# Four consecutive tokens per partition, and w_qkv requested from ScalarE's queue, in an eight-core attention and expert kernel

## The diff under test

Tokens are laid out so that token 4 p + t is in partition p, tile t, for x, adj and the output. A tile's columns are then tokens t, t + 4, ..., and the mask is read from adj with its keys in the same order. The three parts of w_qkv are requested from ACT's stream ahead of its first step. The variance plus epsilon is made by DVE, and POOL takes one power for each root; the second normalisation's two roots have semaphores of their own. The small b_next is requested before w_sq. The four lists of steps are in a new order.

```diff
-            x_d = x.rearrange("b (t p) d -> b p t d", p=P)
-            adj_d = adj.rearrange("b (t p) k -> b p t k", p=P)
-            out_d = out.rearrange("b (t p) d -> b p t d", p=P)
-            wqkv_d = w_qkv.rearrange("(c p) n -> p c n", p=P)
+            x_d = x.rearrange("b (p t) d -> b p t d", t=QT)
+            adj_d = adj.rearrange("b (p t) k -> b p t k", t=QT)
+            out_d = out.rearrange("b (p t) d -> b p t d", t=QT)
...
             load_x(0)
-            load_wqkv(0)
-            load_wqkv(1)
-            load_wqkv(2)
             sp.dma_start(adj_words[:, 0], adj_d[0]).then_inc(adj_in[0], 16)
             load_x(1)
             sp.dma_start(cols[:], columns).then_inc(cols_in, 16)
+            sp.dma_start(bnext_f32[:], b_next).then_inc(bnext_in, 16)
             sp.dma_start(w_raw_sq, w_sq.rearrange("w (c p) n -> p w c n", p=P)).then_inc(wsq_in, 16)
             sp.dma_start(bo_rows[:], b_o.partition_broadcast(P)).then_inc(bo_in, 16)
-            sp.dma_start(bnext_f32[:], b_next).then_inc(bnext_in, 16)
             sp.dma_start(adj_words[:, 1], adj_d[1]).then_inc(adj_in[1], 16)
...
+            wqkv_d = w_qkv.rearrange("(c p) n -> p c n", p=P)
+            for i in range(3):
+                part = wqkv_part(i)
+                act.dma_start(w_raw_qkv[:, :, part], wqkv_d[:, :, part]).then_inc(wqkv_in[i], 16)
             for kind, b, j in ACT_ORDER:
...
                 last.then_inc(moments_done[which], 1)
+                tt = slice(HALF * u, HALF * (u + 1))
+                variance = moments[:, 2 * b + which, tt, 1]
+                wait_alone(dve, moments_done[which], at(2, b, u), dve_passed)
+                last = V.tensor_scalar(var_eps[:, 2 * b + which, 0, tt], variance, EPS, None, ALU.add)
+                if which == LN2:
+                    last = V.tensor_scalar(var_eps[:, 2 * b + which, 1, tt], variance, 1.0 + EPS, EPS * EPS, ALU.mult, ALU.add)
+                last.then_inc(eps_done[which], 1)
...
-            def reciprocal_roots(b, u, which):
+            def reciprocal_root(b, u, which, part, done):
...
                 pool.wait_ge(eps_done[which], at(2, b, u))
-                G.tensor_tensor(rstd[:, 2 * b + which, 0:parts, tt], var_eps[:, 2 * b + which, 0:parts, tt], minus_half[:, 0:parts, tt],
-                                ALU.pow).then_inc(rstd_done[which], 1)
+                G.tensor_tensor(rstd[:, 2 * b + which, part, tt], var_eps[:, 2 * b + which, part, tt], minus_half[:, part, tt],
+                                ALU.pow).then_inc(done, 1)
...
             def x1_roots(b, u):
-                reciprocal_roots(b, u, LN2)
+                reciprocal_root(b, u, LN2, 1, n_rstd_done)
+                reciprocal_root(b, u, LN2, 0, y_rstd_done)
...
-                    G.tensor_scalar(mask[:, b, t, :], adj_u8[:, b, t, :], -1.0, -MASKED, ALU.add,
+                    G.tensor_scalar(mask[:, b, t, :].rearrange("p (s k) -> p s k", s=QT),
+                                    adj_u8[:, b, t, :].rearrange("p (k s) -> p s k", s=QT), -1.0, -MASKED, ALU.add,
                                     ALU.mult).then_inc(mask_done, 1)
```

The starts of POOL's and ACT's lists:

```diff
 POOL_ORDER = [
-    ('roots1', 0, 0), ('roots1', 0, 1), ('masks', 0, 0), ('roots1', 1, 0), ('roots1', 1, 1), ('divide', 0, 0),
-    ('fc1', 0, 0), ('divide', 0, 1), ('divide', 0, 2), ('fc1', 0, 1), ('fc1', 0, 2), ('divide', 0, 3),
+    ('roots1', 0, 0), ('roots1', 0, 1), ('masks', 0, 0), ('roots1', 1, 0), ('divide', 0, 0), ('divide', 0, 1),
+    ('divide', 0, 2), ('roots1', 1, 1), ('fc1', 0, 0), ('divide', 0, 3), ('divide', 0, 4), ('divide', 0, 5),
...
 ACT_ORDER = [
     ('wqkv', 0, 0), ('x', 0, 0), ('wqkv', 0, 1), ('x', 0, 1), ('wqkv', 0, 2), ('k', 0, 0),
-    ('q', 0, 0), ('exp', 0, 0), ('q', 0, 1), ('v', 0, 0), ('bnext', 0, 0), ('exp', 0, 1),
+    ('q', 0, 0), ('q', 0, 1), ('wsq', 0, 0), ('exp', 0, 0), ('k', 0, 1), ('wsq', 0, 2),
```

More of the change, by code:

```diff
@@ L38 @@
     ('xT', 0, 0), ('warm', 0, 0), ('warm', 0, 0), ('warm', 0, 0), ('xT', 0, 1), ('warm', 0, 0),
[L39 to L48, removed]
@@ L49 @@
-    ('nT', 0, 0), ('nT', 0, 1), ('turn', 1, 8), ('values', 1, 0), ('yT', 0, 0), ('yT', 0, 1),
-    ('attn', 0, 0), ('attn', 0, 1), ('scores', 1, 7), ('values', 1, 1), ('turn', 1, 9), ('turn', 1, 10),
+    ('warm', 0, 0), ('qk', 0, 0), ('qk', 0, 2), ('scores', 0, 0), ('qk', 0, 3), ('scores', 0, 1),
+    ('v', 0, 0), ('scores', 0, 2), ('turn', 0, 0), ('turn', 0, 1), ('xT', 1, 0), ('scores', 0, 3),
+    ('turn', 0, 2), ('v', 0, 1), ('scores', 0, 4), ('turn', 0, 3), ('xT', 1, 1), ('scores', 0, 5),
@@ new lines @@
+    ('turn', 0, 4), ('turn', 0, 5), ('qk', 1, 0), ('scores', 0, 6), ('turn', 0, 6), ('turn', 0, 7),
+    ('qk', 1, 1), ('values', 0, 0), ('scores', 0, 7), ('turn', 0, 8), ('turn', 0, 9), ('values', 0, 1),
+    ('scores', 1, 0), ('turn', 0, 10), ('qk', 1, 2), ('scores', 1, 1), ('turn', 0, 11), ('turn', 0, 12),
+    ('qk', 1, 3), ('turn', 0, 13), ('turn', 0, 14), ('scores', 1, 2), ('turn', 0, 15), ('values', 0, 2),
+    ('turn', 1, 0), ('scores', 1, 3), ('values', 0, 3), ('turn', 1, 1), ('scores', 1, 4), ('turn', 1, 2),
@@ L51 @@
+    ('v', 1, 0), ('scores', 1, 5), ('turn', 1, 3), ('turn', 1, 4), ('wo', 0, 0), ('turn', 1, 5),
+    ('wo', 0, 1), ('v', 1, 1), ('turn', 1, 6), ('shift', 0, 0), ('scores', 1, 6), ('turn', 1, 7),
+    ('values', 1, 0), ('nT', 0, 0), ('nT', 0, 1), ('scores', 1, 7), ('yT', 0, 0), ('turn', 1, 8),
+    ('yT', 0, 1), ('attn', 0, 0), ('attn', 0, 1), ('values', 1, 1), ('turn', 1, 9), ('turn', 1, 10),
     ('fc1', 0, 0), ('turn', 1, 11), ('turn', 1, 12), ('fc1', 0, 1), ('fc1', 0, 2), ('turn', 1, 13),
     ('turn', 1, 14), ('fc1', 0, 3), ('turn', 1, 15), ('values', 1, 2), ('fc1', 0, 4), ('fc2', 0, 0),
[10 rows of a table removed]
[10 rows of a table added]
@@ L84 @@
-    ('o', 1, 0), ('split', 1, 15), ('second', 1, 2), ('hidden', 0, 2), ('hidden', 0, 3), ('second', 1, 3),
-    ('o', 1, 1), ('hidden', 0, 4), ('hidden', 0, 5), ('hidden', 0, 6), ('hidden', 0, 7), ('n', 1, 0),
+    ('q', 0, 0), ('q', 0, 1), ('wsq', 0, 0), ('exp', 0, 0), ('k', 0, 1), ('wsq', 0, 2),
+    ('exp', 0, 1), ('exp', 0, 2), ('exp', 0, 3), ('split', 0, 0), ('v', 0, 0), ('x', 1, 0),
+    ('exp', 0, 4), ('split', 0, 1), ('exp', 0, 5), ('exp', 0, 6), ('exp', 0, 7), ('split', 0, 2),
+    ('wattn', 0, 0), ('split', 0, 3), ('v', 0, 1), ('x', 1, 1), ('exp', 0, 8), ('split', 0, 4),
@@ new lines @@
+    ('exp', 0, 9), ('split', 0, 5), ('exp', 0, 10), ('split', 0, 6), ('q', 1, 0), ('exp', 0, 11),
+    ('exp', 0, 12), ('split', 0, 7), ('second', 0, 0), ('exp', 0, 13), ('split', 0, 8), ('k', 1, 0),
+    ('exp', 0, 14), ('exp', 0, 15), ('split', 0, 9), ('second', 0, 1), ('split', 0, 10), ('exp', 1, 0),
+    ('q', 1, 1), ('exp', 1, 1), ('split', 0, 11), ('split', 0, 12), ('exp', 1, 2), ('o', 0, 0),
+    ('split', 0, 13), ('split', 0, 14), ('k', 1, 1), ('exp', 1, 3), ('split', 0, 15), ('second', 0, 2),
@@ new lines @@
+    ('exp', 1, 4), ('split', 1, 0), ('exp', 1, 5), ('exp', 1, 6), ('second', 0, 3), ('exp', 1, 7),
+    ('split', 1, 1), ('o', 0, 1), ('split', 1, 2), ('v', 1, 0), ('exp', 1, 8), ('split', 1, 3),
+    ('split', 1, 4), ('split', 1, 5), ('v', 1, 1), ('exp', 1, 9), ('split', 1, 6), ('split', 1, 7),
+    ('exp', 1, 10), ('exp', 1, 11), ('exp', 1, 12), ('n', 0, 0), ('n', 0, 1), ('yT', 0, 0),
+    ('split', 1, 8), ('second', 1, 0), ('exp', 1, 13), ('yT', 0, 1), ('exp', 1, 14), ('a', 0, 0),
+    ('a', 0, 1), ('split', 1, 9), ('split', 1, 10), ('exp', 1, 15), ('second', 1, 1), ('split', 1, 11),
@@ L86 @@
+    ('split', 1, 12), ('hidden', 0, 0), ('split', 1, 13), ('split', 1, 14), ('o', 1, 0), ('hidden', 0, 1),
+    ('split', 1, 15), ('second', 1, 2), ('hidden', 0, 2), ('hidden', 0, 3), ('second', 1, 3), ('o', 1, 1),
+    ('hidden', 0, 4), ('hidden', 0, 5), ('hidden', 0, 6), ('hidden', 0, 7), ('bnext', 0, 0), ('n', 1, 0),
     ('n', 1, 1), ('yT', 1, 0), ('yT', 1, 1), ('a', 1, 0), ('a', 1, 1), ('y2', 0, 0),
-    ('hidden', 1, 0), ('hidden', 1, 1), ('hidden', 1, 2), ('hidden', 1, 3), ('y2', 0, 1), ('hidden', 1, 4),
@@ L88 @@
-    ('hidden', 1, 5), ('hidden', 1, 6), ('z', 0, 0), ('hidden', 1, 7), ('z', 0, 1), ('z', 0, 2),
+    ('y2', 0, 1), ('hidden', 1, 0), ('hidden', 1, 1), ('hidden', 1, 2), ('hidden', 1, 3), ('z', 0, 0),
+    ('hidden', 1, 4), ('z', 0, 1), ('z', 0, 2), ('hidden', 1, 5), ('hidden', 1, 6), ('hidden', 1, 7),
     ('y2', 1, 0), ('z', 0, 3), ('y2', 1, 1), ('z', 1, 0), ('z', 1, 1), ('z', 1, 2),
@@ L93 @@
     ('stats1', 0, 0), ('stats1', 0, 1), ('normx', 0, 0), ('normx', 0, 1), ('wqkv', 0, 0), ('x', 0, 0),
[L94 to L117, removed]
@@ L118 @@
-    ('add', 1, 3), ('h', 0, 4), ('h', 0, 5), ('residual', 1, 0), ('stats2', 1, 0), ('residual', 1, 1),
-    ('stats2', 1, 1), ('h', 0, 6), ('normy', 1, 0), ('normn', 1, 0), ('normn', 1, 1), ('normy', 1, 1),
[3 rows of a table removed]
-    ('result', 0, 0), ('y2', 1, 0), ('result', 0, 1), ('y2', 1, 1), ('result', 0, 2), ('result', 0, 3),
+    ('wqkv', 0, 1), ('x', 0, 1), ('stats1', 1, 0), ('k', 0, 0), ('q', 0, 0), ('normx', 1, 0),
```

(57 more changed lines are left out.)

10 lines of the change are left out of this document (2 added, 8 removed), and 27 rows, old and new, of tables (DVE_ORDER, PE_ORDER).

## The program it belongs to

```python
def reference(x, adj, ...):
    # attention: 4 heads of 64, masked by adj[b, query, key]
    n = _layernorm(x)
    q, k, v = split_heads(n @ Wq), split_heads(n @ Wk), split_heads(n @ Wv)
    sim = where(adj[:, None], einsum('bhid,bhjd->bhij', q, k) * 64 ** -0.5, -max)
    x = x + merge_heads(softmax(sim) @ v) @ Wo + bo
    # feed-forward: normalised twice, one expert per batch group
    n1 = _layernorm(x)
    normed = _layernorm(n1) * ln_g + ln_b
    x_attn = normed @ attn_w.T + attn_b + n1
    h = gelu(x_attn @ fc1_w[e].T + fc1_b[e])          # 256 -> 1024
    y = h @ fc2_w[e].T + fc2_b[e]                     # 1024 -> 256
    return x + gelu(y @ next_w.T + next_b)
```

## Baseline

| what | before |
|---|---|
| median of 3 runs | 152.59 us (152.3 to 153.19) |
| the profiled execution | 152.99 us, its slowest core's span 151.3 us |
| spans of the 8 cores | 147.1 to 151.3 us |
| PE busy | 142.3 us (94%) |
| weight load of PE busy | 111.1 us (73%) |
| DVE busy | 103.6 us (69%) |
| ACT busy | 94.7 us (63%) |
| POOL busy | 64.8 us (43%) |
| DMA | 6510 packets, 6.58 MB, 6242 of them under 2 KB |

### One profiled run, no edit

The page is one execution under the profiler, slowest core; times in us unless marked ns, Lnnn a source line. Parts: engine busy times, 40 slices in busy tenths (PEclk is TensorE's granted clock), DMA queues, the critical chain, the costliest instruction groups (busy, mean ns, idle before and its releaser), DMA issues.

```text
span 151.3 us, 2439 instructions; the slowest of 8 cores (147.1 to 151.3 us)
## 1 busy us (share of the span) xinstructions
PE 142.3 (94%) x796; PEld 111.1 (73%) x796; DVE 103.6 (69%) x260; ACT 94.7 (63%) x190; POOL 64.8 (43%) x93
## 2 busy tenths in 40 slices
...
GB/s 140 196 270 214 212 121 0 0 0 0 4 256 25 0 0 2 4 0 0 0 0 4 0 0 0 0 2 4 2 0 0 0 0 4 0 0 0 35 41 202
DMA packets 6510, 6.58 MB, mean 44 GB/s; under 512 B 481, under 2 KB 6242, under 8 KB 6498
## 3 DMA queue, kind: packets, MB, share of 16 engines
...
## 4 chain that ended last, share of the span: by engine, by line
PE 73%; DMA 11%; DVE 9%; issue 2%; POOL 2%; ACT 1%; SPq 1%; DVEq 0%
PE work_ps L422 26%; PE pT_ps L542 8%; PE score_ps L598 7%; PE pT_ps L598 7%; DMA w_raw<-in_w_fc 7%; PE score_ps L531 6%; PE o_ps L556 5%; PE o_ps L557 5%; DMA w_raw<-in_w_qkv 4%; PE work_ps L615 3%; PE work_ps L439 2%; DVE xT_lo L813 2%; PE work_ps L618 1%; DVE probs L898 1%; DVE wqkv_split L813 1%
## 5 line engine op out<-in xcount | busy, mean ns | idle before, releaser
L1044 POOL TENSOR_SCALAR probs<-probs,inv_total 128x512 f32<-128x512 f32 x32 | 21.9, 694 | 15.0 <-DVE inv_total L906 14.9
L695 ACT ACTIVATE probs<-probs,shift 128x512 f32<-128x512 f32 x32 | 22.9, 720 | 4.2 <-DVE shift L898 4.1
L813 DVE TENSOR_TENSOR pT_lo<-pT_ps,pT_hi 128x512 fp32r<-128x512 f32 x32 | 21.6, 681 | 4.7 <-ACT pT_hi L651 4.5
L898 DVE CUSTOM_DVE_ANT_0 probs<-score_ps,mask 128x512 f32<-128x512 f32 x32 | 21.2, 682 | 4.5 <-PE score_ps L531 4.2
L813 DVE TENSOR_TENSOR wqkv_split<-hid,qk 128x512 fp32r<-128x512 f32 x16 | 11.0, 688 | 16.4 <-ACT qk L651 16.3
L651 ACT ACTIVATE pT_hi<-pT_ps 128x512 fp32r<-128x512 f32 x32 | 18.4, 594 | 5.7 <-PE pT_ps L542 4.6
L542 PE MATMUL pT_ps<-ident,probs 128*128 128x128 f32 x128 | 18.8, 282 | 3.2 <-POOL probs L1044 2.6
L542 PEld LDWEIGHTS pT_ps<-ident,probs 128*128 128x128 f32 x128 | 14.6, 143 | 8.5 <-POOL probs L1044 4.6
L766 ACT ACTIVATE hid<-work_ps,cols 128x512 f32<-128x512 f32 x16 | 11.0, 685 | 10.9 <-PE work_ps L422 10.6
L531 PE MATMUL score_ps<-qk 64*128 64x512 f32 x96 | 16.0, 439 | 0.6 <-DVE shift L898 0.5
L556 PE MATMUL o_ps<-pT_hi,v_cat 128*128 128x512 f32 x32 | 13.3, 415 | 0.2 <-DVE o_f L927 0.2
...
## 6 DMA issues: line engine op xcount, KB each, us to landing
...
```

The source lines that it names most:

```text
L695: A(probs[:, i, :], probs[:, i, :], ACT.Exp, bias=shift[:, i:i + 1], scale=-1.0, accum_out=total[:, i:i + 1]).then_inc(exp_done, 1)
L813: V.tensor_tensor(dst, src, f32(hi), ALU.subtract).then_inc(done, 1)
L898: V.tensor_tensor_reduce(out=probs[:, i, :], in0=score_ps[g % 2][:], in1=mask[:, b, t, :], scale=-SCALE, scalar=3.0e38, op0=ALU.add, op1=A ...
L1044: G.tensor_scalar(probs[:, i, :], probs[:, i, :], inv_total[:, i:i + 1], 1.0, ALU.mult, ALU.mult).then_inc(probs_done["pool"], 1)
```

## On the chip

New time over old: 1.0071, so slower.

| | before | after |
|---|---|---|
| median | 152.59 us (17 runs, 151.51 to 154.64) | 153.74 us (17 runs, 152.70 to 155.63) |
| ratio to before | | 1.0071, 95% interval 1.0037 to 1.0105 |
| the profiled execution | 152.99 us | 154.85 us |
| spans of the 8 cores in it | 147.1 to 151.3 us | 148.3 to 153.1 us |

The kernel became 0.7% slower; 148.4 us was forecast.

A forecast was written before the change was run, and what follows sets the result against it. TensorE, busy 94% of the span, was taken to set the end. From 152.6 us, less 2.3 (idle), 1.7 (clock) and 0.5 (start), came 148.1; plus 0.3 for new waits, 148.4 us, range 146.5 to 151.2.

The forecast's parts named there:

- the one for the start: At the start, ScalarE waits until 7.59 us for w_qkv's first part; requested at about 0.8 us, it comes 0.5 us earlier.
- The hole between 18 and 25 us: TensorE idles 2.8 us there in the slowest core, waiting behind GpSimd's first fc1 conversion; 2.3 us counted as removed.
- The new order of GpSimd: Three divisions, not one, before GpSimd's first fc1 step, so a late transfer holds up less; no size of its own.
- the fc1 weights would land earlier: Longer runs of x and adj, and three requests fewer in SP's stream, bring fc1 earlier; no size of its own.
- The slow clock: After the 18 to 25 us stretch, granted clock 0.66 for 5 us costs about 1.7 us; all counted as removed.
- The layout: Four tokens per partition lengthen the runs of x and adj, helping fc1 weights land earlier; no size of its own.
- The 0.3 us for small new waits of the new order: Added to the forecast sum for small new waits from the reordered steps: 0.3 us.
- The strongest way to a slower kernel: GpSimd's mask from bytes four apart takes twice 0.66 us a tile, delaying masks and divisions 2.6 us per batch: 154 us.

## Afterwards

### Why the prediction was wrong

**The main cause.** Requesting w_qkv from ACT's queue at 0.79 us puts it beside x, which SP requests at the same moment, and x then lands late. VectorE's statistics of the second half of x, its first step on that half, started at 5.8 to 7.7 us in the eight cores instead of 4.6 to 5.6, and TensorE's first score products at 16.6 us in the mean instead of 14.4, in the slowest core at 19.7. With w_qkv put back on SP behind x, and all else as changed, the kernel took 0.987 of the time before (0.980 to 0.994), against 1.0071 with the request from ACT (1.0037 to 1.0105): 1.0071 / 0.987 = 1.020, some 3.1 us, give or take 1. The mean start was then 15.0 us. Holding w_qkv back on ACT until x had landed brought the statistics of x to 3.6 to 4.2 us for the first half and 5.1 to 6.4 for the second, though at the price of a w_qkv in use only at 12.2 us or later and of a kernel of 159.1 us. Holding adj and all behind it back instead left the second half of x at 5.7 to 8.1 us and took 152.68 us, 1.000 of before (0.996 to 1.004). So w_qkv is the main part of the 3.1 us; a share of some 1 us may belong to adj and the second x, which move up when w_qkv leaves SP's stream, and that is not settled.

**The step that failed** is the one for the start: w_qkv, "requested at about 0.8 us, beside x, it should come some 0.5 us earlier, since x and the normalisation hold the first products too", for a gain of 0.5 us. w_qkv did come earlier, by 0.8 us in the slowest cores and by 1.8 us in the mean (5.5 instead of 7.3 us), and that was worth nothing, since the path now went through x. I named x as the other thing that holds the first products and then gave it no price for sharing the transfers' bandwidth. A number for that could be read in the trace before: the statistics of all 512 KB of x could start by 4.63 us, from a request at 0.8 us, and from 6 to 10 us, with the queue full, the DMA engines of core 5 were busy 95% at 277 GB/s (the last three columns: clock, share, GB/s):

```profile
6.00:10.00 4.00, 3.75 (x22) 2.26 (x21) 3.18 (x7) 2.41 (x5) 0.91 (x2) 1.00 0.95 277
```

At that rate the 768 KB of w_qkv are 2.8 us of transfer, and half of them ahead of x's last bytes are 1.4 us. That estimate, a loss instead of a gain of 0.5 us, is near the 1.6 us that the request from ACT cost in the mean start (16.6 against 15.0 us). It does not give the 4.5 us of the slowest core (19.7 against 15.2 us), part of which is slow clock.

The Trainium skill has the rule on its page "DMA: Bandwidth & Descriptors", in the section "Rules for kernel authors": spreading transfers over several issuing engines does not add bandwidth, because all of them run on the same 16 DMA engines and interleave. The section "Queues, rings and completion order" of that page of the Trainium skill adds that each DMA engine takes turns between the queues. The runs agree that the two share: on one queue x came ahead of w_qkv (first statistics at 3.5 to 4.6 us), on two both moved together (4.0 to 5.2 us for x, and w_qkv earlier). They do not show equal shares, as the w_qkv requested late from ACT, told of at the end, got less than half.

**The hole between 18 and 25 us**, where TensorE waited for GpSimd and GpSimd for the fc1 weights, was forecast to go, and it went: TensorE's time from the first scores to its last product is 129.9 us in all cores, where it was 129.2 to 133.7. Two reasons had been given, and only one held. The new order of GpSimd, three divisions ahead of the first fc1 step, held: GpSimd never waited for these weights. The other, that the fc1 weights would land earlier, failed in the changed kernel: VectorE's new list splits the last part of w_qkv so late that fc1 was requested at 16.1 to 20.9 us instead of 11.3 to 12.1 and landed at 20.9 to 25.7 us instead of 19.6 to 22.2. The prediction had not looked at what releases that request. The size fits the slowest core alone, 3.8 us where 4.0 were counted (2.3 of idle time and 1.7 of clock), and the mean over the cores is only 131.1 - 129.9 = 1.2 us. The term was read from the core that was slowest before; a fault at the start hits other cores, and the slowest of eight counts again.

**The slow clock**, 1.7 us, was counted as removed. It moved: in the slowest core after, TensorE stood still 2.77 us waiting for x, and the granted clock was 0.60 and 0.55 in the two stretches of 4 us behind it. With ten more warm-up products that core kept its full clock and took 151.3 us instead of 153.1, but the kernel only went from a ratio of 1.007 to 1.003, with intervals that overlap. And five of the 15 executions of the changed kernel behind its ratio had no core with a mean clock below 0.995; they took 152.7 to 153.3 us, no less than the kernel before. So late data is the larger part of the loss, though the extra products cost something themselves and the exact share is not measured.

**The layout**, to which only an earlier landing of fc1 was credited, is what carries the gain, and by itself it does so in the way that was said. Alone on the kernel before it took 0.979 of the time (149.84 us against 153.18 in the same session), 3.3 us less. The packets went from 6510 to 5230 for the same 6.58 MB, the transfers ahead of fc1 ran faster, fc1 was converted from 19.2 to 20.7 us on instead of 19.6 to 22.3, and TensorE did not lose its clock: 13 of the 14 executions of the kernel before that its ratio is taken against have a core with a mean clock of 0.989 or less, and none of the four with the layout alone. That the longer pieces are what makes the transfers faster fits this, but was not tried apart from the rest of the layout.

**The 0.3 us for small new waits of the new order** was too little. With w_qkv on SP, the kernel with the new lists and with epsilon on VectorE took 0.987 of before, and the one with only the layout 0.979: about 0.8%, 1.3 us, though their intervals (0.980 to 0.994 and 0.972 to 0.985) overlap. The traces say it more plainly: TensorE needs 128.8 us from the first scores to its last product with the old lists where GpSimd does not wait for fc1 (all eight cores with w_qkv from ACT alone, to 129.0, and the best with the layout alone), and 129.9 us with the new. TensorE has two new waits in the trace after, 1.1 us of the scores for VectorE's masking and 0.8 us of the products with the values for the split of v, and has lost one of 0.7 us for GpSimd's divisions, which the layout alone still shows. The step that VectorE took over puts 0.4 us between the two halves of x (1.45 us between their statistics instead of 1.07), but little of it reaches the first scores: their mean is 15.0 us with w_qkv on SP and 14.8 with the layout alone. Which of the reordered steps causes the waits was not tried.

**The strongest way to a slower kernel** named in the prediction, a mask that takes twice as long when it reads bytes four apart, did not happen: a tile took 0.67 to 0.73 us in the mean of each core instead of 0.65 to 0.67, and the layout alone made the kernel faster. The kernel came out slower by a mechanism that was not on the list.

By the ratios: layout -3.3 us, lists and epsilon +1.3 us, the request from ACT +3.1 us, together +1.1 us, as measured (153.74 - 152.59 = 1.15 us). These are steps from one kernel to the next, so they add up by construction, and in another order they have other sizes: on the kernel before, the request from ACT alone cost 0.4% (-0.2 to 1.0), since there the later start also took away the wait for fc1.
